# Norms taken batch by batch, and a last layer rounded in runs of two pairs of tiles

**Trace summary.** One profiled execution on the slowest core, in us unless ns is written; L12 is line 12 of the kernel. 1 busy time (PEld: TensorE's weight loads), 2 busy tenths in 40 slices (PEclk: granted clock), 3 DMA queues, 4 the chain that ended last, 5 costly groups with the idle time before them and its releaser, 6 DMA issues.

```text
span 157.7 us, 2669 instructions; the slowest of 8 cores (153.9 to 157.7 us)
## 1 busy us (share of the span) xinstructions
PE 143.2 (91%) x950; PEld 122.0 (77%) x950; DVE 106.3 (67%) x233; ACT 92.9 (59%) x217; POOL 47.8 (30%) x87
## 2 busy tenths in 40 slices
PE   7579877997879998999998999999999999999991
PEld 7368646987779687778886499889899987898980
DVE  4506877989775851639998735668967699163991
ACT  3211798966679546999922443769484782504911
POOL 3484756995754047000000100132222102010000
PEclk9957999999999999999999999999999999999999
DMA  3799970000000039999930000000000000000001
GB/s 100 175 279 375 320 263 4 2 0 8 0 0 4 0 100 337 312 295 274 407 141 0 0 4 0 2 0 0 2 4 0 0 0 0 4 0 0 0 0 67
DMA packets 2862, 13.72 MB, mean 87 GB/s; under 512 B 793, under 2 KB 1570, under 8 KB 2210
## 3 DMA queue, kind: packets, MB, share of 16 engines
q1 hardware_dynamic: 2850, 13.56, 26.6%
HBM read 13.30 MB, written 0.26 MB: 86 GB/s over the span
## 4 chain that ended last, share of the span: by engine, by line
PE 63%; DVE 15%; ACT 10%; DMA 4%; issue 4%; POOL 1%; SPq 1%; DVEq 0%; ACTq 0%
PE bank L369 8%; PE bank L1206 8%; PE bank L1248 7%; PE bank L944 6%; PE bank L931 5%; DMA front<-in_front 4%; PE bank L1217 4%; PE bank L1234 3%; PE bank L545 3%; PE bank L1151 2%; PE bank L1166 2%; ACT blocks L661 2%; PE bank L461 2%; PE bank L1225 2%; PE bank L523 1%
## 5 line engine op out<-in xcount | busy, mean ns | idle before, releaser
L369 PE MATMUL bank<-ones 128*128 128x128 f32 x198 | 28.4, 289 | 1.0 <-DVE ones L762 1.0
L369 PEld LDWEIGHTS bank<-ones 128*128 128x128 f32 x198 | 25.6, 201 | 1.8 <-DVE ones L762 1.0
L1292 POOL TENSOR_TENSOR vision_probs<-vision_probs,vision_den 128x512 f32<-128x512 f32 x8 | 8.3, 1039 | 33.3 <-DVE vision_den L1317 33.3
L362 POOL TENSOR_TENSOR ln_rstd<-ln_var,minus_half 128x2 f32<-128x2 f32 x4 | 2.8, 706 | 45.0 <-DVE ln_var L352 39.5
L1279 ACT ACTIVATE vision_probs<-vision_scores,vision_top 128x128 f32<-128x128 f32 x32 | 12.5, 392 | 5.7 <-DVE vision_top L1309 5.7
L1206 PE MATMUL bank<-xt,vis_qo 128*128 128x256 f32 x64 | 15.0, 380 | 0.0
L1248 PE MATMUL bank<-vis_qo,vision_mixed_t 128*128 128x256 f32 x64 | 15.0, 379 | 0.0
L1248 PEld LDWEIGHTS bank<-vis_qo,vision_mixed_t 128*128 128x128 f32 x64 | 12.2, 190 | 1.7
L1206 PEld LDWEIGHTS bank<-xt,vis_qo 128*128 128x128 f32 x64 | 11.8, 190 | 1.4
L835 DVE TENSOR_REDUCE top<-bank 128x4 f32<-128x512 f32 x16 | 10.7, 686 | 3.4 <-PE bank L523 3.4
L632 ACT ACTIVATE probs<-bank 128x512 f32<-128x512 f32 x16 | 9.7, 607 | 4.5 <-PE bank L545 4.3
(11 more groups left out here) (205 smaller groups left out, 318.4 us busy)
## 6 DMA issues: line engine op xcount, KB each, us to landing
vis_qo<-in_vis SPq DMA_DIRECT2D x2, 2048.0 KB, 22.5
gated_raw<-in_gated SPq DMA_DIRECT2D x1, 3072.0 KB, 13.4
moe<-in_moe SPq DMA_DIRECT2D x1, 2816.0 KB, 16.2
vis<-in_vis SPq DMA_DIRECT2D x1, 1024.0 KB, 8.1
front<-in_front SPq DMA_DIRECT2D x3, 256.0 KB, 6.6
moe<-in_moe SPq DMA_DIRECT2D x1, 392.0 KB, 8.6
rows<-in_rows SPq DMA_DIRECT2D x1, 388.0 KB, 7.4
x<-in_x SPq DMA_DIRECT2D x1, 256.0 KB, 3.4
```

Source lines behind the costliest of these rows:

```text
L369: last = pe.matmul(o[:, 0:P], t.ones[:], t.ones[:], start=True, stop=True)
```

**Old kernel.**

| what | before |
| --- | --- |
| time, median of 2 (lowest to highest) | 158.8 us (158.7 to 158.91) |
| the profiled execution's own time | 159.45 us |
| its span on the slowest core (all cores) | 157.7 us (153.9 to 157.7) |
| busy: PE / DVE / ACT / POOL | 143.2 / 106.3 / 92.9 / 47.8 us |
| share of the chain that ended last: PE / DVE / ACT / POOL | 63% / 15% / 10% / 1% |
| filler matmuls on ones (L369), share of that chain | 8% |

**Reference program.**

```python
def _layernorm(x, axis=-1, eps=1e-05):
    m = jnp.mean(x, axis=axis, keepdims=True)
    v = jnp.var(x, axis=axis, keepdims=True)
    return (x - m) / jnp.sqrt(v + eps)
...
def _qdot(x, w, out_dtype=BF16):
    return jnp.dot(x.astype(E4M3), w.astype(E4M3), preferred_element_type=out_dtype)
ff_gate = _qdot(x, w_gating[0])              # 256 -> 1024
gate_value = jax.nn.gelu(ff_gate)
ff1 = _qdot(x, w_gating[1])
activations = gate_value * ff1
outputs = _qdot(activations, w_linear)       # 1024 -> 256
```

**Change tried.** Each norm adds epsilon and asks for the power as soon as one batch has its moments; GpSimd takes two powers of one column instead of one of two. VectorE writes the normalised halves after both batches' epsilon. In the last layer VectorE copies the up halves of pairs 0 and 1 from PSUM, and does product, mask, limit and add over two pairs at once (1024 columns), in tiles that now lie side by side; the subtraction stays one per pair, so that TensorE is told of each pair. The filler matmuls ahead of the four pairs go from 2, 7, 5, 5 to 8, 0, 9, 0.

```diff
     for b in range(NB):
         arrive(b)
         c.step(dve, dve.bn_stats(t.stats[:, b, :], x[:, b, :]))
-        c.do(dve.bn_aggr(t.moments[:, b, :], t.stats[:, b, :]))
-    c.join(dve)
-    t.norms += 1
-    dve.tensor_scalar(t.var[:], t.moments[:, :, 1], EPS, None, ALU.add).then_inc(t.sem("ln_var_ready"), 1)
-    dve.wait_ge(t.sem("ln_rstd_ready"), t.norms)
+        c.step(dve, dve.bn_aggr(t.moments[:, b, :], t.stats[:, b, :]))
+        dve.tensor_scalar(t.var[:, b:b + 1], t.moments[:, b, 1:2], EPS, None, ALU.add).then_inc(t.sem("ln_var_ready"), 1)
     for b in range(NB):
+        t.norms += 1
+        dve.wait_ge(t.sem("ln_rstd_ready"), t.norms)
         dve.tensor_scalar(xn[:, b, :], x[:, b, :], t.moments[:, b, 0:1], t.rstd[:, b:b + 1],
                           ALU.subtract, ALU.mult).then_inc(s_ready, 1)
...
 def inverse_root(pool, t, n):
-    pool.wait_ge(t.sem("ln_var_ready"), n)
-    pool.tensor_tensor(t.rstd[:], t.var[:], t.half[:], ALU.pow).then_inc(t.sem("ln_rstd_ready"), 1)
+    for b in range(NB):
+        pool.wait_ge(t.sem("ln_var_ready"), NB * (n - 1) + b + 1)
+        pool.tensor_tensor(t.rstd[:, b:b + 1], t.var[:, b:b + 1], t.half[:, b:b + 1], ALU.pow).then_inc(t.sem("ln_rstd_ready"), 1)
...
-    UP_ON_DVE = (0,)
+    UP_ON_DVE = (0, 1)
     ROOM = 4
+    FILL = (8, 0, 9, 0)
...
-            warm(pe, t, (2, 7, 5, 5)[i], 2)
+            if self.FILL[i]:
+                warm(pe, t, self.FILL[i], 2)
             pe.wait_ge(sem("act8_ready"), i + 1)
...
             if i in self.UP_ON_DVE:
                 ps.wait_filled(dve, ("up", i))
                 ps.empty(dve.tensor_scalar(self.up[i][:], ps[("up", i)][:], -1.0, None, ALU.mult), ("up", i))
-            ps.wait_emptied(dve, ("up", i))
-            dve.wait_ge(sem("gelu_ready"), i + 1)
-            prod, room, total = self.prod[i][:], self.room[i][:], self.sum[i][:]
-            dve.tensor_tensor(prod, self.gate[i][:], self.up[i][:], ALU.mult).then_inc(sem("prod_ready"), 1)
+        for i in range(self.PAIRS // 2):
+            for j in range(2):
+                ps.wait_emptied(dve, ("up", 2 * i + j))
+            dve.wait_ge(sem("gelu_ready"), 2 * i + 2)
+            prod, room, total, act8 = (self.run(name, i) for name in ("prod", "room", "sum", "act8"))
+            dve.tensor_tensor(prod, self.run("gate", i), self.run("up", i), ALU.mult).then_inc(sem("prod_ready"), 1)
             dve.wait_ge(sem("prod_ready"), i + 1)
             c.step(dve, binade(dve, prod, room, I16))
             c.step(dve, dve.tensor_scalar(room, room, 1.5 * 2.0 ** SMALLEST, 2.0 ** self.ROOM, ALU.max, ALU.mult))
             c.step(dve, dve.tensor_tensor(total, room, prod, ALU.add))
-            dve.tensor_tensor(self.act8[i][:], total, room, ALU.subtract).then_inc(sem("act8_ready"), 1)
+            for j in range(2):
+                at = slice(j * 2 * T, (j + 1) * 2 * T)
+                dve.tensor_tensor(act8[:, at], total[:, at], room[:, at], ALU.subtract).then_inc(sem("act8_ready"), 1)
```

More of the change, by code:

```diff
@@ L1419, in __init__ @@
         two = 2 * T
-        self.gate, self.up, self.prod, self.room, self.sum, self.act8 = (
-            [sb(f"g_{name}{i}", [P, two], BF16) for i in range(n)] for name in ("gate", "up", "prod", "room", "sum", "act8"))
+        whole = {name: sb(f"g_{name}", [P, n * two], BF16) for name in ("gate", "up", "prod", "room", "sum", "act8")}
+        self.gate, self.up, self.act8 = ([whole[name][:, i * two:(i + 1) * two] for i in range(n)] for name in ("gate", "up", "act8"))
+        self.run = lambda name, i: whole[name][:, 2 * i * two:2 * (i + 1) * two]
         self.res = sb("g_out", [P, NB, D], BF16)
```

**Predicted.** VectorE was taken to set the order in the last layer, its five operations per pair running without a gap. Sum: 158.8 - 0.4 (last layer) - 0.2 (norms) = 158.2 us, between 157.6 and 158.9.

**Effect.** Slower: a run takes 1.1% more time than it did.

The kernel after takes 160.85 us (median of 30 executions) against 158.69 us for the kernel before (29); the ratio is 1.0109, 95% interval 1.008 to 1.0139, so about 1% slower. It is not the quotient of the two medians, since every ratio here leaves out the executions in which the cores of one die run longer at a lower granted clock (in every kernel some take about 176 us, at about 0.82) and those more than 1.5% above their kernel's fastest, so that some rest on two or three executions.

What follows compares the result with a forecast made beforehand.

Steps and rivals of the forecast that it cites:

- a gain of about 0.1 us at the last, about 0.1 at the second: Last and second norms: splitting epsilon and power by batch gains about 0.1 us each, less than the power's 0.7 us.
- the nothing at the first norm: First norm: the batch-wise split gains nothing, as its wait is hidden behind loads and matmuls.
- the ways to a slower kernel: Strongest one named: in the last layer, a late start not earned back, about 159.8 us; slower by over 2%: chance 0.02.
- wide operations at twice the narrow price: Last layer, VectorE: 1024-column operations cost twice the narrow ones, late start not earned back, about 159.8 us; no own chance.
- 0.2 us were put down: All four norms: total gain 0.2 us, about 0.1 at the last and about 0.1 at the second.
- The wide operations were put at 0.70 and 0.43 us: Last layer, VectorE at 1024 columns: product 0.70 us and mask 0.43 us, against 0.43 and 0.29 at 512.
- the 1.55 us that were put down: Last layer, VectorE: two runs of two pairs, each 3.04 us against 3.82, save 1.55 us together.
- the second gelu starts as forecast: Last layer: without the up copy ahead, the second gelu starts near 146.3 instead of 146.64, ending near 146.95.
- The net gain was put at 0.4 us: Last layer: last rounding 0.5 us earlier despite VectorE starting 1.07 us later, less some 0.1 us given back.
- the 0.1 us that the third pair's products were to give back: Last layer: products of the third pair, just ahead, take some 0.1 us off the 0.5 us gain.

**Why the prediction was wrong.**

**The outcome.** The forecast was 158.2 us, between 157.6 and 158.9, a small gain; the kernel takes 160.85 us, with a ratio of 1.0109 to the kernel before (1.008 to 1.0139), a small loss. The main cause is the place of one instruction in VectorE's stream. The batch-wise norm adds one VectorE instruction at the first norm, and that puts a stall of about 0.4 us just ahead of a tiny VectorE operation in the first attention layer (the third of four in which maxima are negated, line 845 of the kernel before). It shows by itself: the kernel before with nothing but one idle memset of a 128x1 column ahead of its first norm took 1.0244 times the time (1.0097 to 1.0392), with the same stall on all eight cores; the kernel after with three such memsets took 0.9975 times the time of the kernel before (0.9939 to 1.0012), without it.

**The chain from 0.4 us to 2 us.** On core 0 the operation started 0.54 us behind the last maximum instead of 0.14. It met GpSimd's next subtraction and was held for all of it: 1.20 us instead of 0.50. TensorE, which transposes the result, stood for 1.91 us instead of 0.79, and behind that its granted clock was at the lower level (1.2 GHz) from 34.75 to about 41.6 us. The transposes of the second norm came at 58.47 us instead of 55.52. In the profiled executions such a fall between 33 and 44 us showed on seven of eight cores after the change and on none before; since the slowest core counts, one of eight is enough in an execution. With the norms alone changed, the cores with the long hold and no fall spanned 155.4 and 155.8 us, those with the fall 156.1 to 157.3, and the two that were hardly held 154.2 and 154.3: by these spans the hold cost over 1 us and the fall up to 2 more.

**The step that failed.** The prediction priced the four norms by their own waits: a gain of about 0.1 us at the last, about 0.1 at the second, and "nothing at the first and third, hidden behind loads and matmuls". The step that failed is the nothing at the first norm: its own wait may be hidden, but its cost was not that of the wait. Its one more instruction brought the late negation, and on core 0 TensorE's idle time there grew by 1.12 us (0.79 to 1.91), before anything that the clock then cost. That the number of instructions there shifts everything behind it in VectorE's stream was not considered, nor named among the ways to a slower kernel; the one named there, wide operations at twice the narrow price, did not come.

**The norms' gain.** 0.2 us were put down, and none came. The last norm's transposes start 3.13 us behind the start of the filler matmuls in both kernels, so the fillers set them, although both halves are now ready 0.3 us before the fillers end (143.69 against 143.98 on core 3 after). On core 0 of the kernel after with three memsets the second norm's transposes start at 55.53 us, at 55.52 before: they wait for the key matmuls. One column of GpSimd's power also takes 0.55 to 0.68 us where two took 0.69 to 0.72, so splitting it saves little of it.

**The last layer.** This step held in mechanism and nearly in size. The wide operations were put at 0.70 and 0.43 us and took 0.69 and 0.43; the two runs together saved the 1.55 us that were put down (6.18 us from the first product to the end of the last rounding, 7.73 before); the second gelu starts as forecast, 0.34 us earlier in the stage than before (2.43 us behind its first matmul, 2.77 before). The net gain was put at 0.4 us and is 0.28: the first product waits 0.13 us behind the gelu's end rather than 0.03, and the 0.1 us that the third pair's products were to give back were given back. With the last layer alone changed the kernel took 1.0001 times the time (0.9942 to 1.0059): a gain of this size is not resolved.

**What is shown and what is inferred.** Shown: the count of VectorE instructions ahead decides whether the stall is there (58 ahead of it: on no core; 59, by the norms or by one memset: on all; 62: on none), and the stall with GpSimd's subtraction behind it is what costs TensorE its time; with one memset more in the kernel before, on the one core where GpSimd was idle at that moment, the stall came (0.55 us) but the operation took 0.19 us and no fall of the clock followed. Inferred: that the stall is VectorE's crossing into its next block of instructions. A packet on an instruction queue starts about 1.2 us behind the end of the last maximum in both kernels, and at 26 us with three memsets more; that it is VectorE's no view says. The Trainium skill's page "Runtime: NRT & Kernel Launch", section "Instruction fetch mechanics", says that an engine's sequencer fetches its next block by itself and that the cost of crossing is mostly hidden. If the stall is that crossing, the cost stands in the open here, about 0.4 us (0.46 us of issue against 0.05) just behind a wait on a semaphore, and the measurement decides. What takes that time no run shows. Why the clock stayed up on some cores with the same idle time of 1.9 us is open too, and it was not tried to move GpSimd's subtractions out of the way.

**What to carry to other kernels.**

An instruction added in idle time is not free if it moves a stall of the stream behind it to a bad place (here 0.4 us, probably the crossing into the next block of instructions): when a kernel becomes slower far from the edit, compare untouched short operations in the two traces, and look for "issue" time in the chain of waits ahead of them. A cheap test is to add one to three idle memsets to the engine's stream ahead of the place and see whether the loss comes or goes. Short VectorE operations that TensorE waits for are better not run beside back-to-back GpSimd operations: here 0.4 us of lateness was rounded up to a whole one of those (1.13 us), and on seven of eight cores TensorE's clock fell behind the gap.

**What the hardware showed unexpectedly.**

- One idle 128x1 memset cost an eight-core kernel of 159 us about 2.4% (1.0244, 1.0097 to 1.0392), and three took 1.3 points back out of another (1.0109 to 0.9975).
- On core 0 of the kernel after, a stretch of 2 us in which TensorE was busy for 0.10 us was followed by a fall of its granted clock to 1.2 GHz, which came back only some 7 us later although TensorE was busy throughout by the profile; one core (core 6) kept the clock behind the same wait of 1.90 us.
- With three idle memsets added to the kernel after, the fetch on core 0 showed some 6 us earlier (at 26 us, 32.3 without them), not just three operations earlier; if it is VectorE's, its stream is read well ahead of its work.
